# Constant matmuls issued by TensorE before and inside the routing prologue of three expert mixtures

## The edit

A helper issues `count` products of the constant tile `ones_r` (128 x 128, fp32r, all ones) with itself into one half of a PSUM bank that nothing reads at that time. TensorE runs it after its wait for the gate's weights and before the first transposes (24 times in mixture 0, whose row statistics are known from the stage before, 60 times in mixtures 1 and 2), 3 times in each of the 13 turns of the gate loop, and 90 times between the three counting products and the first 22 slot products.

```diff
@@ def mixture ... block.tensor @@
                 ins.then_inc(scored, 1)
 
+            def hold(count):
+
+                for _ in range(count):
+                    pe.matmul(pup[1][0][:, 0:P], g.ones_r[:, :], g.ones_r[:, :], start=True, stop=True)
+
+            hold(24 if known else 60)
             for a in range(NT + 2):
                 if a < NT:
                     turn(a)
                 if a > 1:
                     score(a - 2)
+                hold(3)
 
             pe.wait_ge(picked, 1)
             pe.matmul(pcount[:, 0:E], g.ones_r[:, :], upto_tile[:, :, NT - 1], start=True, stop=True).then_inc(counted, 1)
...
                                         start=(k == 0 and i == 0), stop=(k == 1 and i == NT - 1))
                 ins.then_inc(count, 1)
 
+            hold(90)
             pe.wait_ge(spread, 2)
             pe.wait_ge(in_row_dve, 1)
             pe.wait_ge(in_row_pool, NT)
```

## The program it belongs to

```python
# mixture n = 0, 1, 2: (experts, hidden) = (16, 1024), (8, 1024), (8, 768); best 2 of the experts per token
logits = xt @ gate_w                       # mixture 0 adds a bias
w, idx = top_k(logits, 2)                  # weights: a softmax (mixture 0: over all experts)
for e in range(E):
    h = silu(xt @ W1[e]) * (xt @ W3[e])    # mixture 0: relu(xt @ W1[e] + b1[e])
    out = out + h @ W2[e] * comb[:, e:e + 1]
```

## Baseline

| | before |
|---|---|
| median of 3 runs | 2095.21 us |
| profiled execution | 2107.74 us |
| span of its profile | 2105.3 us |
| TensorE matmuls busy | 1774.0 us (84%) x12936 |
| VectorE busy | 1431.0 us (68%) |
| ScalarE busy | 1082.7 us (51%) |
| GpSimd busy | 624.5 us (30%) |
| mean granted TensorE clock | 0.908 |

### Its profile

The page is one execution under the profiler, slowest core; times in us unless marked ns, Lnnn a source line. Parts: engine busy times, 40 slices in busy tenths (PEclk is TensorE's granted clock), DMA queues, the critical chain, the costliest instruction groups (busy, mean ns, idle before and its releaser), DMA issues. The chain is left out here.

```text
span 2105.3 us, 38588 instructions
## 1 busy us (share of the span) xinstructions
PE 1774.0 (84%) x12936; PEld 1662.2 (79%) x12936; DVE 1431.0 (68%) x2666; ACT 1082.7 (51%) x1814; POOL 624.5 (30%) x407
## 2 busy tenths in 40 slices
PE   6897796889894649799999976999996788379997
PEld 4796695888894545699999975999994578379997
DVE  4663764787686475899999974556654398646664
ACT  2333332677783314576776743666663243246764
POOL 0110211464451000233242202444440055124443
PEclk9999896899997779899999976999998899579998
DMA  1220224367622220100000041444212121424432
GB/s 53 83 69 26 75 69 151 113 202 224 185 39 49 88 90 7 48 29 28 15 27 14 15 153 38 145 145 126 45 25 51 46 70 41 150 66 107 138 79 52
DMA packets 54087, 167.16 MB, mean 79 GB/s; under 512 B 7122, under 2 KB 34130, under 8 KB 46386
## 3 DMA queue, kind: packets, MB, share of 16 engines
q1 hardware_dynamic: 29986, 134.93, 18.3%
q0 software_dynamic: 18240, 24.92, 6.9%
q10 hardware_dynamic: 5776, 6.24, 0.8%
HBM read 144.17 MB, written 23.28 MB: 80 GB/s over the span
## 5 line engine op out<-in xcount | busy, mean ns | idle before, releaser
L1608 PE MATMUL mix_pup<-mix_rows_t,mix_up 128*128 128x128 f32 x4432 | 518.7, 278 | 11.7 <-ACT mix_rows_t L1666 11.7
L1608 PEld LDWEIGHTS mix_pup<-mix_rows_t,mix_up 128*128 128x128 f32 x4432 | 511.2, 194 | 13.7 <-ACT mix_rows_t L1666 13.7
L1899 DVE TENSOR_TENSOR mix_down<-mix_w_down,mix_down 128x2048 fp32r<-128x2048 f32 (+1 forms) x95 | 206.2, 2170 | 172.0 <-ACT mix_down L1699 172.0
L1967 POOL DMA_INDIRECT slot_out<-mix_y,mix_ids x95 | 153.9, 1620 | 393.1 <-ACT mix_y L1673 264.0
L1958 POOL DMA_INDIRECT mix_rows<-slot_rows,mix_ids x95 | 205.2, 2160 | 88.8 <-PE mix_prow L1594 47.3
L57 PE MATMUL mix_pout<-mix_down,mix_h_t 128*128 128x256 f32 x702 | 207.9, 296 | 2.7 <-ACT mix_y L1673 1.5
L59 PE MATMUL mix_pout<-mix_down,mix_h_t 128*128 128x256 f32 x702 | 200.0, 285 | 0.0
L58 PE MATMUL mix_pout<-mix_down,mix_h_t 128*128 128x256 f32 x702 | 200.0, 285 | 0.0
L1524 ACT COPY mix_up<-mix_w_up 128x1800 f32 (+2 forms) x95 | 160.5, 1689 | 67.4 <-issue 66.5
L1034 ACT CAST heads_att_t<-heads_turned 128x512 fp32r<-128x512 f32 (+1 forms) x352 | 132.1, 462 | 108.3 <-PE heads_turned L982 108.3
L1699 ACT CAST mix_down<-mix_w_down 128x2048 fp32r (+1 forms) x95 | 167.5, 1763 | 22.4 <-PE mix_pout L59 20.5
(11 more groups left out here) (339 smaller groups left out, 3869.2 us busy)
## 6 DMA issues: line engine op xcount, KB each, us to landing
mix_w_down<-in_w_down SPq DMA_DIRECT2D x24, 1024.0 KB
mix_w_up<-in_w_up SPq DMA_DIRECT2D x16, 1028.0 KB, 5.3
mix_w_up<-in_w_up SPq DMA_DIRECT2D x8, 2048.0 KB, 7.8
att_adj<-in_adj_rows SPq DMA_DIRECT2D x22, 704.0 KB, 4.0
mix_w_up<-in_w_up SPq DMA_DIRECT2D x8, 1536.0 KB, 6.6
spread_adj<-in_adj_t SPq DMA_DIRECT2D x11, 704.0 KB, 4.1
heads_mask<-in_adj_rows SPq DMA_DIRECT2D x11, 704.0 KB, 4.0
gat_adj<-in_adj_t SPq DMA_DIRECT2D x11, 704.0 KB, 4.0
```

Source lines behind the costliest of these rows:

```text
L1608: ins = pe.matmul(pup[b][k][:, (m - m0) * P:(m - m0 + 1) * P], up[u][:, w:w + P], rows_t[u][:, c, :], start=(c == 0), stop=(c == DC - 1))
L1899: dve.tensor_tensor(low[:, :].unsqueeze(1), weights.down[:, bass.ds(own_side, 1), 0:KH * D], high[:, :].bitcast(F32).unsqueeze(1), ALU.sub ...
L1967: pool.indirect_dma_start(out=acc[:, :], out_offset=bass.IndirectOffsetOnAxis(ap=ids[:, j:j + 1], axis=0), in_=y[u][:, :], in_offset=None, ...
```

## Forecast, written ahead of the run

The prediction took the gate loop to be bound by TensorE at half clock. Its terms, +6 (mixtures 1 and 2), -2 (mixture 0) and -6 (routing), summed to -2 us, giving 2094 us, range 2081 to 2136.

## Measured

The edit cost 3.2% of the run time.

The changed kernel takes 2162.27 us, the median of 4 runs (2159.63 to 2168.58), against 2095.25 us for the kernel before beside it (4 runs, 2094.24 to 2097.26). The ratio is 1.0323 with a 95% interval of 1.0299 to 1.0347: 67 us slower.

The account below looks back on a forecast made before the run.

Parts of the forecast that it names:

- a narrow product costs 0.22 us at that level: First slot products: at half clock a product takes 0.22 us whatever its narrow width; at full clock half, 0.11 us.
- the 90 fit into the wait ahead of the slot products: Routing: 90 added products fit at full clock (9.9 us) into TensorE's 11.7 us idle, leaving about 2 us idle.
- The step that failed: Added products ahead of the gate loop: the clock rises after about 5 us, as in the first slot's dense products.
- the 60 products ahead of the gate loop: Before the first transposes, mixture 1: 13 us at half clock, about 9 if the clock rises, ending 4.6 us late.
- the loop, forecast to shrink from 13.2 to 11.8 us: Gate loop, mixture 1: 66 records and 39 added products at 0.11 us take 11.8 us, for 13.2 before.
- the stretch between the counting and the slot products: Routing: the 22 slot products gain part of their 2.4 us; with the rest 2 us per mixture, 6 in all.
- In mixture 0, forecast to win 2 us: Gate loop, mixture 0: starts some 4 us late, runs in 14.2 us for 20.3 at half clock, so wins 2.
- the forecast of about 3 us lost per mixture: Mixtures 1 and 2: late start and shorter gate loop together lose about 3 us each, +6 in the sum.
- The strongest way to the slower side: Gate loop: three added products per turn don't keep the clock; 12 to 14 us per mixture, about 2135 us; slower 0.39.

## Looking back

### Why the prediction was wrong

The forecast was 2094 us, no change, with 2081 to 2136 as its range; the kernel took 2162.27 us, 67 us more than before.

**What was right.** The gate loop is bound by TensorE at 1.2 GHz (in mixture 1 it took 13.3 us there, and 10.5 us at full clock with 13 products added), and a narrow product costs 0.22 us at that level. That price held for the added ones: 60 in 13.06 us, 90 in 19.44 us. The prediction said that the 90 fit into the wait ahead of the slot products at full clock (9.9 us); it put no price on 90 of them at half clock, which don't fit in the 12.6 us between the counting and the slot products.

**The step that failed** was that the clock would rise after about 5 us of added products, as it does in the products of a mixture's first slot. It never rose ahead of those, in any of the three mixtures. In mixture 1 TensorE was busy for 19.00 of 19.00 us with the 90 added products, at a granted clock of 0.50 throughout. With that step the terms built on it turned over, in mixture 1: the 60 products ahead of the gate loop, sized at 9 us, took 13; the loop, forecast to shrink from 13.2 to 11.8 us, took 21.7 us, 8.4 more than before and nearly the 8.6 us of its 39 added products at 0.22 us; and the stretch between the counting and the slot products, forecast to win 2 us with what follows, lost 7.3. In mixture 0, forecast to win 2 us ahead of that stretch, the start and the loop lost 11.2. (The 11.8 us were summed as 105 products at 0.11 us, which is 11.6; the forecast of about 3 us lost per mixture holds with either.)

**The main cause of the 67 us** is thus added work on TensorE's own path at 1.2 GHz. From the issue of the gate's load to the first slot's products the three mixtures take 17.4, 24.5 and 22.8 us longer, 64.7 us in all. Taking the 90 away alone brought the time to 2140.5 us, 21.8 us back, close to their overrun in the traces (6.2 us in mixture 0 and 7.3 in each of the others, 20.8 in all).

**Why the clock stayed down** is shown by three runs. With the same tile of ones read four times over, so that each load of the weights is followed by 512 columns in place of 128, and a quarter as many products, the clock reached 1.00 and the kernel took 2094.89 us. With the ones multiplied as fp32 in place of fp32r, half as many products and so the same number of records but for the loop, it reached 1.00 too, and the kernel took 2099.19 us (one run). With the shape and counts of the change but numbers from the kernel's random input in place of the ones, it rose in none of these stretches and the kernel took 2160.77 us. So neither the constant data nor the unread result is the reason, nor the load on the DMA queues, which were nearly silent while the 90 ran: it is the form of the product, a 128-column fp32r one behind a reload of its weights. More columns behind each load, or fp32 in place of fp32r, was enough to raise the clock. What it is in the form that counts stays open. The reload alone is not it, nor the pace of the records: at 0.50 the fp32 records came as densely as the fp32r ones, 11 records and 11 loads of weights in 2.00 us, and still brought the clock up. The products of a mixture's first slot, from which the prediction took its 5 us, are fp32 ones as well. The prediction took a busy TensorE for one whose clock rises, and the kernel before already had a warning in it: its gate loop is busy in all of 2.00 us at 0.50.

**The rule that busyness raises the clock.** The Trainium skill, on the page "TensorE: Matmul & The Clock Gate", section "Part 1: The HAM clock gate (the "warmup" mystery)", has the full clock follow a spell of sustained busyness and says that this is a matter of time, "not a number of matmuls". By that rule the 60 and the 90 would have run mostly at 2.4 GHz. The trace disagrees for this form of product (19.00 of 19.00 us busy at 0.50) and agrees for the 512-column and the fp32 forms, which reached 1.00 some 4 to 6 us after their start in mixture 1. Where they differ, the measurement decides.

**The strongest way to the slower side** was named in the prediction as a clock that the three added products in each turn of the gate loop fail to keep, at about 2135 us. Its direction was right, and its price was too small: it counted the 39 products of the loop and late starts of 4 to 5 us, where the first transposes came 3.6, 9.5 and 7.8 us later behind the issue of the gate's load, and it left out the 20.8 us by which the 90 overran their gap.

**And had the clock risen?** With 512 columns per load it did, and that kernel took 2094.89 us, ratio 0.9992 (0.9979 to 1.0005). That this meets the forecast total of 2094 us is luck in part, for the parts differ: the prologues of mixtures 1 and 2 were 1.7 and 3.5 us shorter than before (the forecast had each about 1 us longer), and that of mixture 0, where the clock fell back in the gate loop, was 4.6 us longer (the forecast had it 4 us shorter). Behind the loop the clock is lost again: in mixture 1 TensorE idled 5.23 us for GpSimd ahead of the slot products, which then ran at half clock as before, and 5.22 us for ScalarE ahead of the first slot.

### What to carry to other kernels

Before products are added to hold or raise TensorE's clock, measure that their form raises it: look for the granted clock in a window in which they run alone, since a busy share of 100% doesn't show it (19.00 of 19.00 us busy, clock 0.50). Then weigh their time at half clock, for that is what they cost until it rises, against the gap they stand in; whatever doesn't fit in the gap delays the work behind it. Even where the clock rises, only the stretch that TensorE bounds gains, and the clock can be gone again behind it, as here in a wait of 5.23 us.

### What the runs showed of the hardware that was not expected

- Ninety products of 128 fp32r columns, each with its weights loaded anew, ran back to back for 19.44 us at a granted clock of 0.50, with ones and with drawn numbers alike. Ninety records of 128-column fp32 products, as dense in the trace while the clock was at 0.50, brought it to 1.00 and took 11.92 us.
- The first 22 slot products, of 30 fp32r columns each, ran at full clock behind the fp32 products (2.67 us), but in mixtures 1 and 2 the clock fell to 0.50 before the last of them was done, so ahead of the wait behind them.
- The clock also held at 1.00 through a gate loop of 8-column products and transposes once one 512-column product stood in each turn (mixture 1, 1252 to 1254 us: 1.00), but in mixture 0, with its bias product in each turn, the same loop fell back to 0.50. Where the border lies was not tried.
- One added product of 128 fp32r columns costs as much at half clock as one of 30 columns (19.44 / 90 = 0.22 us and 4.81 / 22 = 0.22 us), and a 512-column one costs only about twice that (15 in 6.38 us, 0.43 us each, nearly all at 0.50).
